# Row statistics of X taken in the stage that finishes the tiles, in pairs, and kept until the norm; scaled rows by VectorE and ScalarE in turns

## The chip, the cores and the metric

The kernel runs on one core of a Trainium2 chip. The metric is device time in microseconds: the median of 3 runs of the kernel before is 3111.99 us (3111.59 to 3112.34). The five engines are TensorE (PE, with its weight loads PEld), VectorE (DVE), ScalarE (ACT), GpSimd (POOL) and SyncE (SP).

## What is computed

A transformer of four layers, L0 to L3, over x of 128 sequences x 32 positions x 128 features in f32. Each layer adds three blocks to x, each of a normalized x, and most blocks begin with

```python
def _layernorm(x, axis=-1, eps=1e-05):
    m = jnp.mean(x, axis=axis, keepdims=True)
    v = jnp.var(x, axis=axis, keepdims=True)
    return (x - m) / jnp.sqrt(v + eps)

x = x + _L0_xattn_ref(_layernorm(x, axis=-1), ctx_1024, ctx_1024, ...)   # "x0"
x = x + _L0_attn_ref(_layernorm(x, axis=-1), ...)                        # rwkv, "a0"
x = x + _L0_ffn_ref(_layernorm(x, axis=-1), ...)                         # mixture of experts, moe0
...                                                                      # L1: x1, a1 (attn8), f1 (butterfly FFN)
...                                                                      # L2: x2, a2 (rglru), moe2;  L3: x3, a3, f3 (moe)
return x
```

Twelve norms in all: x0, a0, moe0, x1, a1, f1, x2, a2, moe2, x3, a3, f3. A norm takes mean and variance of each of the 4096 rows over its 128 features.

## The kernel before

X stays on the chip as 32 tiles (TILES) of 128 rows x 128 features (P = 128); GROUPS = 8 groups of GT = 4 tiles. The program is a chain of stages, and each is a block of one instruction stream per engine that is closed before the next begins. Inside a block the engines are ordered by semaphores only: `sig(name, n)` makes one, `then_inc` raises it, `wait_ge` waits.

**norm** (from L305) is the first stage of nearly every layer. VectorE goes through four quarters of 8 tiles: 8 `bn_stats` (L371), which leave six numbers a row, then six small operations on 128x8 (L373 to L381) for -mean and variance. POOL raises the variance to the power -0.5 (`rstd`, L350) and multiplies `nmr = mean * rstd` (L352) for the quarter. ScalarE scales the first NA groups of tiles as `X * rstd + nmr` (L416; NA is 5 or 6, and 2 in a norm with two gates), VectorE the remaining groups as `(X + mean) * rstd` (L395), after its statistics. TensorE transposes the four tiles of a group (L448), ScalarE (in norms without products VectorE too, L386) copies the transposed group out of PSUM (L422), and in a norm with products (`jobs`) TensorE multiplies it by weights (L463). Norms ahead of a mixture of experts also store the scaled rows, and the first of them adds the scaled rows back to X on POOL (L358).

The stages that finish tiles of X, one tile after the other:

- **attn16** (x0 and a3). A loop of steps over 32 tiles, written out by Python; `run(stages, depth)` appends depth steps, and the order of the code is the order on each engine. Per step VectorE reduces a maximum of the scores in PSUM (`mx`, L642), subtracts it (L643), transposes (L634, L651), sums and takes a reciprocal (L656); POOL builds masked keys (L504), normalizes `e` (L530) and, for the tile of five steps earlier, adds the result to X (L541).
- **xattn** (x1, x2, x3). 128 batches, four to a tile, in a loop with eight batches in its body and eight ahead of it (`run`). TensorE transposes probabilities (L1792, L1799), VectorE builds `a` from PSUM (L1954), reduces it (`oT`, L1944) and adds a finished tile to X (L1963); POOL multiplies `qb` (L1759), `PB` (L1767) and normalizes `sx` (L1774). TensorE's L1799 waits for the `a` of the batch before.
- **attn8** (a1). One tile to a step, two steps in the loop body; L1298 to L1331 are VectorE's part. POOL meanwhile runs the butterfly sums for the weights of the FFN that follows.
- **butterfly_ffn** (f1), through `experts`: TensorE's products, and VectorE's additions to X for each of the 8 groups.

`rwkv` (a0), `rglru` (a2) and `moe` (moe0, moe2, f3) call `norm` in the same way.

Of the kernel before, what the change touches and what calls it, by code (L numbers as in the profile page):

```python
# [53 lines left out]
for _n, _w in CONSTS.items():  # L54
# [11 lines left out]
           "var_ready", "rstd_ready", "stat_ready", "xn_ready", "xd_ready", "xnT_psum", "xnT_ready", "xnT_copied",  # L66
# [82 lines left out]
def program(nc, T, out):  # L149

    with ExitStack() as ctx:
# [17 lines left out]
        rstd = sb("rstd", [P, TILES])  # L169

# [10 lines left out]
        def w(name):  # L181
            return W[:, WAT[name], :]
# [122 lines left out]
        def norm(add_back=False, XN=None, fetch=None, jobs=(), gates=(), loading=False, logits=None):  # L305


            with ExitStack() as c2:
                QT = TILES // 4
                NA = (5, 6, 5, 6)[len(jobs)] if len(gates) < 2 else 2  # L310
                NC = NA if not jobs else GROUPS
                NP = 2 if jobs else 4
                order = list(range(GROUPS)) if jobs or gates else [0, 1, 2, 5, 3, 6, 4, 7]
                st = hold(c2, "stats", [P, TILES, 6])
                var, dif, nmr = (hold(c2, n, [P, TILES]) for n in ("var", "dif", "nmr"))
                nhalf = hold(c2, "nhalf", [P, QT])
                xn = hold(c2, "xn", [P, TILES, P]) if XN is None else XN
                var_ready, rstd_ready, stat_ready = (sig(n, 4) for n in ("var_ready", "rstd_ready", "stat_ready"))
                xa_ready, xd_ready = sig("xn_ready", NA), sig("xd_ready", GROUPS - NA)
                xnT_psum = sig("xnT_psum", GROUPS)  # L320
                xnT_act, xnT_dve = sig("xnT_ready", NC), sig("xnT_copied", GROUPS - NC)
# [5 lines left out]
                def wait_normed(eng, g):  # L327

                    eng.wait_ge(*(xa_ready(g + 1) if g < NA else xd_ready(g - NA + 1)))

                def wait_turned(eng, g):

                    eng.wait_ge(*(xnT_act(g + 1) if g < NC else xnT_dve(g - NC + 1)))
# [12 lines left out]
                def _(pool):  # L346
                    for q in range(4):
                        qs = slice(q * QT, (q + 1) * QT)
                        pool.wait_ge(*var_ready(q + 1))
                        pool.tensor_tensor(rstd[:, qs], var[:, qs], nhalf[:], ALU.pow).then_inc(rstd_ready.sem, 1)  # L350
                        pool.wait_ge(*rstd_ready(q + 1))
                        pool.tensor_tensor(nmr[:, qs], mean[:, qs], rstd[:, qs], ALU.mult).then_inc(stat_ready.sem, 1)  # L352
# [10 lines left out]
                def _(dve):  # L363
                    st_ = Steps(dve, sig, "dve_step")
                    st_.count(dve.memset(nhalf[:], -0.5))
                    for q in range(4):
                        qs = slice(q * QT, (q + 1) * QT)
                        if loading and q % 2 == 0:
                            dve.wait_ge(*x_loaded[q // 2](1))
                        for t in range(q * QT, (q + 1) * QT):  # L370
                            st_.count(dve.bn_stats(st[:, t:t + 1, :], X[:, t:t + 1, :]))  # L371
# [10 lines left out]
                                                 op0=ALU.mult, op1=ALU.add).then_inc(var_ready.sem, 1)  # L382
# [5 lines left out]
                    for k in range(GROUPS):  # L388
                        if NA + k < GROUPS:
                            if k == 2 and not jobs:  # L390
                                turned(NC)
                            dve.wait_ge(*rstd_ready((NA + k) // 2 + 1))
                            for j in range(GT):
                                t = (NA + k) * GT + j
                                ins = dve.tensor_scalar(xn[:, t, :], X[:, t, :], mean[:, t:t + 1], rstd[:, t:t + 1],  # L395
                                                        ALU.add, ALU.mult)
                                if j < GT - 1:
                                    st_.count(ins)
                            ins.then_inc(xd_ready.sem, 1)
# [1815 lines left out]
```

## Time and profile before

| | us |
|---|---|
| median of 3 runs | 3111.99 (3111.59 to 3112.34) |
| span of the profiled execution | 3109.3 |
| TensorE busy | 2512.4 (81%) |
| VectorE busy | 2181.0 (70%) |
| ScalarE busy | 1837.4 (59%) |
| POOL busy | 1778.5 (57%) |

The shares are means over stages with different limits, so the tables below are read stage by stage. In a table of windows each line is a stretch from:to in us, its length, the busy time of each engine with its count of instructions, then PEclk, the mean granted clock of TensorE (1.00 is 2.4 GHz, 0.50 is 1.2 GHz). A timeline line has start, duration, engine, line and operation, output <- inputs with shapes, how many instructions in a row, and in brackets the engine's idle time before and what ended it. A line of waits has the total, the number of times, and the longest. A line of a source view has the shortest, median and longest duration in ns.

### The profile page before, as it was taken

The page shows a single profiled execution, that of the slowest core. Times are in us where ns is not written, and L with a number is a line of the kernel's source. Part 1 is how long each engine was busy: PE and PEld are TensorE (multiplying, and loading weights), DVE is VectorE, ACT ScalarE, POOL GpSimd, SP SyncE. Part 2 cuts the span into 40 slices and gives each one's busy share as a digit, 9 for nine tenths or more (in the row PEclk, how much of TensorE's full clock was granted, in tenths as well). Part 3 has the DMA queues.
Part 4 walks back from the last instruction along what each step waited for, and adds up shares of the span by engine and source line. Part 5 has one row for each costly group of instructions (what it writes and reads, how often), then busy time and mean ns, then how long its engine had stood idle before and what let it go on. Part 6 is the DMA issues. An engine that isn't in the chain of part 4 may idle for free. (4 is left out here: it accounts for less than half of the span.)

```text
span 3109.3 us, 102666 instructions
## 1 busy us (share of the span) xinstructions
PE 2512.4 (81%) x30014; PEld 1987.5 (64%) x30015; DVE 2181.0 (70%) x7908; ACT 1837.4 (59%) x5857; POOL 1778.5 (57%) x1942
## 2 busy tenths in 40 slices
PE   4964789489999879888999982489669999979571
PEld 2843777367777678766777751477547777758551
DVE  5978522478888868727888887642279999979525
ACT  3841244279999733348999975124358888857220
POOL 1822377457777654026777762047547777748271
PEclk9975699799999989899999996579889999999585
DMA  2002355411111130003333310135534544500132
GB/s 103 3 1 108 96 154 152 116 41 39 41 39 41 29 130 0 0 1 79 79 79 78 78 43 1 65 108 155 145 86 115 115 117 114 115 4 3 55 106 67
DMA packets 195908, 225.55 MB, mean 73 GB/s; under 512 B 24899, under 2 KB 166211, under 8 KB 194724
## 3 DMA queue, kind: packets, MB, share of 16 engines
q1 hardware_dynamic: 183076, 197.57, 24.2%
q0 software_dynamic: 12672, 25.98, 3.1%
q8 instruction: 85, 1.39, 0.2%
q14 instruction: 75, 0.61, 0.1%
HBM read 201.69 MB, written 21.76 MB: 72 GB/s over the span
## 5 line engine op out<-in xcount | busy, mean ns | idle before, releaser
L1774 POOL TENSOR_TENSOR sx<-sx,rs 128x1028 f32<-128x1028 f32 x384 | 731.9, 1906 | 283.0 <-DVE rs L1922 282.8
L1867 ACT ACTIVATE sx<-sx,nm 128x257 f32<-128x257 f32 x1536 | 771.4, 506 | 116.0 <-DVE nm L1910 115.5
L1910 DVE CUSTOM_DVE_ANT_0 sx<-bank,rows 128x257 f32<-128x257 f32 x1024 | 410.9, 421 | 52.3 <-PE bank L1857 48.0
L1577 ACT ACTIVATE hT<-bank,B 128x128 f32<-128x128 f32 x714 | 206.1, 368 | 278.8 <-PE bank L1545 274.9
L350 POOL TENSOR_TENSOR rstd<-var,nhalf 128x8 f32<-128x8 f32 x48 | 79.1, 1647 | 407.6 <-DVE var L381 407.6
L1867 ACT ACTIVATION_READ_ACCUMULATOR sx<-sx,nm 128x1 f32 x1536 | 290.3, 189 | 0.0
L1857 PE MATMUL bank<-kT,qb 32*128 32x257 f32 x3072 | 278.7, 428 | 0.0
L1929 DVE COPY pt<-bank 128x512 f32<-128x512 f32 x384 | 263.6, 686 | 1.8 <-PE bank L1792 1.6
L1811 PEld LDWEIGHTS bank<-W,ct 128*128 128x128 f32 x1536 | 218.4, 192 | 57.5 <-DVE nm L1910 22.5
L1792 PE MATMUL bank<-C,sx 128*128 128x128 f32 x1536 | 251.7, 286 | 2.7 <-POOL sx L1774 2.6
L1603 DVE TENSOR_TENSOR yb<-bank,b2s 128x128 f32<-128x128 f32 x159 | 46.4, 292 | 292.1 <-PE bank L1558 288.8
L1841 PE MATMUL bank<-pt,vs 128*32 128x128 f32 x6144 | 245.5, 277 | 4.6 <-ACT pt L1876 4.6
L1805 PE MATMUL bank<-ct,W 128*128 128x257 f32 x768 | 234.8, 388 | 16.9 <-DVEq L1897 15.3
L1811 PE MATMUL bank<-W,ct 128*128 128x128 f32 x1536 | 240.7, 280 | 6.8 <-DVE nm L1910 2.5
L1792 PEld LDWEIGHTS bank<-C,sx 128*128 128x128 f32 x1536 | 160.8, 141 | 130.4 <-issue 69.2
L1799 PE MATMUL bank<-C,sx 128*128 128x128 f32 x1536 | 233.8, 275 | 0.0
L1910 DVE CUSTOM_DVE_ANT_0 sx<-bank,maskq 128x257 f32<-128x257 f32 x512 | 206.5, 423 | 29.0 <-PE bank L1857 27.1
L1876 ACT COPY pt<-bank 128x512 f32<-128x512 f32 x384 | 218.5, 569 | 8.7 <-PE bank L1799 8.6
L1558 PE MATMUL bank<-W,hT 128*128 x1428 | 213.9, 292 | 11.4 <-issue 6.2
L1545 PE MATMUL bank<-xT,W 128*128 128x128 f32 x1428 | 213.8, 293 | 0.3
L1558 PEld LDWEIGHTS bank<-W,hT 128*128 128x128 f32 x1428 | 183.1, 199 | 31.4 <-issue 29.3
L1759 POOL TENSOR_TENSOR qb<-QT,C 128x128 f32<-128x128 f32 x384 | 154.8, 404 | 66.4 <-PE bank L1857 35.2
(383 smaller groups left out, 5700.0 us busy)
## 6 DMA issues: line engine op xcount, KB each, us to landing
ct<-in_ctxT SPq DMA_DIRECT2D x384, 128.5 KB
W<-in_L_w SPq DMA_DIRECT2D x159, 256.0 KB
rows<-rows_x SPq DMA_DIRECT2D x256, 128.5 KB
keep<-rows_keep SPq DMA_DIRECT2D x128, 128.5 KB
yg<-copy_outs SPq DMA_DIRECT2D x40, 256.0 KB
token_rows<-XN SPq DMA_DIRECT2D x24, 256.0 KB, 2.3
W<-in_L_w SPq DMA_DIRECT2D x1, 6144.0 KB, 16.9
W<-in_L_w SPq DMA_DIRECT2D x39, 128.0 KB
```

The lines of the kernel that those rows point to most:

```text
L1558: ins = pe.matmul(B[6 + q][:, 0:P], hT[:, q, c * P:(c + 1) * P], W2[:, bass.ds(e, 1), c, :].rearrange("p e n -> p (e n)"), start=(c == 0), ...
L1774: pool.tensor_tensor(sx[:, j, :, 0:KEYS], sx[:, j, :, 0:KEYS], rs[:, j, :].unsqueeze(2).to_broadcast([P, 4, KEYS]), ALU.mult).then_inc(p_r ...
L1792: ins = pe.transpose(B[6][:, h * P:(h + 1) * P], sx[:, j, h, 0:P], ident)
L1799: ins = pe.transpose(B[7][:, h * P:(h + 1) * P], sx[:, j, h, P:2 * P], ident)
L1805: pe.matmul(B[4][:, 0:KEYS], w(name + "_k"), ct[j][:], start=True, stop=True).then_inc(k_psum.sem, 1)
L1811: ins = pe.matmul(B[5][:, c * P:(c + 1) * P], ct[j][:, c * P:(c + 1) * P], w(name + "_v"), start=True, stop=True)
L1841: ins = pe.matmul(B[7][32 * h:32 * h + 32, 2 * P:3 * P], vs[:, j8, c * P + 32 * h:c * P + 32 * h + 32], pt[:, q, c, h * P:(h + 1) * P], st ...
L1857: pe.matmul(B[h][:, 0:KEYS], qb[p, q].rearrange("p j s -> p (j s)"), kT[p, q, :], start=True, stop=True, tile_position=(32 * h, 0)).then_i ...
L1867: ins = act.activation(sx[:, j, h, 0:KEYS], sx[:, j, h, 0:KEYS], ACT.Exp, bias=nm[:, j, h:h + 1], scale=-1.0, accum_out=sm[:, j, h:h + 1])
L1876: act.copy(pt[:, q, 1, :], B[7][:]).then_inc(pT2_ready.sem, 1)
L1910: dve.tensor_tensor_reduce(sx[:, j, h, 0:KEYS], B[h][:, 0:KEYS], add, -1.0, 3.0e38, ALU.add, ALU.min, nm[:, j, h:h + 1]).then_inc(s_summed ...
L1929: dve.tensor_copy(pt[:, q, 0, :], B[6][:]).then_inc(pT_ready.sem, 1)
```

## The change

The row statistics of X get a class of their own, `Rows(carried)`. For seven norms (a0, a1, f1, x2, a2, a3, f3) `carried` is 30: the stage before takes the statistics of tiles 0 to 29 in pairs, as they are finished, and keeps mean, variance, `rstd` and `nmr` in buffers that last. The norm itself takes only those of tiles 30 and 31, with the six small operations as before on 128x2. The other five norms use `Rows(0)` and keep their four quarters. `nhalf`, `var` and `nmr` become lasting buffers; `nhalf` is set once.

```diff
+        class Rows:
+            def __init__(self, carried):
+                self.carried = carried
+                self.first = carried // 2
+                self.rest = [(carried, TILES)] if carried else [(q * TILES // 4, (q + 1) * TILES // 4) for q in range(4)]
+                self.parts = [(2 * k, 2 * k + 2) for k in range(self.first)] + self.rest
...
+        def measure(dve, rows, tile, slot):
+            if not isinstance(tile, int):
+                dve.sem_inc(sig.sems["dve_passed"], 1)
+            dve.bn_stats(pair_st[:, slot:slot + 1, :], X[:, bass.ds(tile, 1), :]).then_inc(rows.measured.sem, 1)
+        def gather_pair(dve, rows, tile):
+            dve.wait_ge(*rows.measured(tile + 2))
...
+            dve.bn_aggr(pair_mv[:, 0, :], pair_st[:, 0, :]).then_inc(rows.gathered.sem, 1)
+            dve.bn_aggr(pair_mv[:, 1, :], pair_st[:, 1, :]).then_inc(rows.gathered.sem, 1)
+        def keep_pair(dve, rows, tile):
+            dve.wait_ge(*rows.gathered(tile + 2))
+            dve.tensor_scalar(mean[:, bass.ds(tile, 2)], pair_mv[:, :, 0], -1.0, None, ALU.mult)
+            dve.tensor_scalar(var[:, bass.ds(tile, 2)], pair_mv[:, :, 1], EPS, None, ALU.add).then_inc(rows.var_ready.sem, 1)
+        def root_pair(pool, rows, tile, pair):
+            pool.wait_ge(*rows.var_ready(pair + 1))
+            pool.tensor_tensor(rstd[:, bass.ds(tile, 2)], var[:, bass.ds(tile, 2)], nhalf[:, 0:2], ALU.pow).then_inc(rows.rstd_ready.sem, 1)
+        def shift_pair(pool, rows, tile, pair):
+            pool.wait_ge(*rows.rstd_ready(pair + 1))
+            pool.tensor_tensor(nmr[:, bass.ds(tile, 2)], mean[:, bass.ds(tile, 2)], rstd[:, bass.ds(tile, 2)], ALU.mult)\
+                .then_inc(rows.stat_ready.sem, 1)
```

In the norm a string says which engine scales each group (D VectorE, A ScalarE) and which copies it; VectorE's scaling becomes `X * rstd + nmr` and so waits for `nmr`:

```diff
-                NA = (5, 6, 5, 6)[len(jobs)] if len(gates) < 2 else 2
-                NC = NA if not jobs else GROUPS
+                if st_rows.carried:
+                    by_act = ("DADADADA", "DADADADA", "DADDADDA", "DADAADAA")[len(jobs)] if len(gates) < 2 else "DDDDDDDD"
+                else:
+                    by_act = ("AAAAADDD", "AAAAAADD", "AAAAADDD", "AAAAAADD")[len(jobs)] if len(gates) < 2 else "AADDDDDD"
+                if jobs:
+                    turned_by = "AAAAAAAA"
+                elif st_rows.carried:
+                    turned_by = "ADADADAD"
```

Where the stages take the work. In attn16, VectorE at the end of its step (its depth goes from 1 to 4) and POOL at the end of its own (depth 5 to 7):

```diff
+                        u = t - 6
+                        if ok(u) and u < next_rows.carried:
+                            dve.wait_ge(*x_added(u + 1))
+                            measure(dve, next_rows, u, u % 2)
+                            if u % 2 == 1:
+                                gather_pair(dve, next_rows, u - 1)
+                                keep_pair(dve, next_rows, u - 1)
...
+                        u = t - 8
+                        if ok(u) and u % 2 == 1 and u < next_rows.carried:
+                            root_pair(pool, next_rows, u - 1, u // 2)
+                        if ok(u - 1) and u % 2 == 0 and u - 1 < next_rows.carried:
+                            shift_pair(pool, next_rows, u - 2, u // 2 - 1)
```

In xattn (`r_` is the batch in the body of eight), VectorE after its reduction of `oT` and ahead of `a`, POOL at the end of its step; `run` writes out 16 steps ahead of the loop instead of 8:

```diff
+                        if r_ == 3 and x_past(x, 17):
+                            root_pair(pool, next_rows, tile0, pair)
+                        if r_ == 4 and x_past(x, 17):
+                            shift_pair(pool, next_rows, tile0, pair)
...
+                        if r_ % 4 == 0 and ok(x - 12):
...
+                                dve.wait_ge(*x_added(tl + 1))
+                                measure(dve, next_rows, tl, (r_ - 12) // 4 % 2)
...
+                        if r_ == 1 and x_past(x, 17):
+                            gather_pair(dve, next_rows, tile0)
+                        if r_ == 2 and x_past(x, 17):
+                            keep_pair(dve, next_rows, tile0)
```

In attn8 VectorE does `measure` for tile t - 2 at the end of its step, and `gather_pair` and `keep_pair` once a pair is complete; POOL does all roots and shifts in a loop behind its butterfly. In `experts` VectorE does the same for the tiles of a group after the additions of the next, with the last pair behind the last addition, and POOL runs its loop behind the additions of the bias row.

## Rows read from the trace of the kernel before

**Rows 1.** The page's first line: span of the profiled execution.

```profile
span 3109.3 us, 102666 instructions
```

**Rows 2.** Table of windows, the norm ahead of attn8 (a1).

```profile
core 0: us, PE busy (x) PEld busy (x) DVE busy (x) ACT busy (x) POOL busy (x), PEclk, DMA share, GB/s
...
1080.10:1096.60 16.50, 8.10 (x32) 5.86 (x32) 14.37 (x72) 10.30 (x25) 7.39 (x8) 0.53 0.14 39
...
```

**Rows 3.** Timeline of the norm ahead of rglru (a2), all engines.

```profile
...
1851.16 1.64 DVE L371 BATCH_NORM_STATS2 stats<-X 128x6 f32<-128x128 f32 x8
...
1853.48 0.17 DVE L381 SCALAR_TENSOR_TENSOR var<-var,dif 128x8 f32<-128x8 f32 x1
...
1857.38 1.11 PE L448 MATMUL bank<-C,xn 128*128 128x128 f32 x4 [6.90 <-ACT xn L416]
...
1859.82 3.62 PE L463 MATMUL bank<-XNT,W 128*128 128x512 f32 x4
...
1860.76 6.24 DVE L395 TENSOR_SCALAR xn<-X,mean,rstd 128x128 f32<-128x128 f32 x24
1860.92 1.76 POOL L350 TENSOR_TENSOR rstd<-var,nhalf 128x8 f32<-128x8 f32 x1 [0.48 <-DVE var L381]
...
1863.89 1.88 PE L463 MATMUL bank<-XNT,W 128*128 128x512 f32 x4
...
```

**Rows 4.** Tables of windows: xattn x2, attn16 x0, attn16 a3, attn8, butterfly FFN.

```profile
1450.00:1800.00 350.00, 348.32 (x4246) 262.44 (x4242) 308.08 (x1258) 331.97 (x1152) 275.11 (x314) 1.00 0.36 79
...
90.00:170.00 80.00, 75.40 (x1807) 66.65 (x1804) 74.18 (x151) 65.48 (x172) 67.55 (x81) 1.00 0.01 3
2790.00:2870.00 80.00, 78.58 (x1888) 69.17 (x1889) 76.27 (x159) 56.58 (x157) 71.69 (x85) 1.00 0.01 3
...
1140.00:1200.00 60.00, 54.96 (x1546) 50.72 (x1536) 49.51 (x119) 20.11 (x50) 58.82 (x46) 1.00 0.00 0
...
1318.80:1380.50 61.70, 59.00 (x328) 42.38 (x328) 8.28 (x38) 22.95 (x33) 9.85 (x8) 0.97 0.00 1
...
```

**Rows 5.** Timeline of one tile of attn16 a3, VectorE and POOL.

```profile
...
2822.45 0.63 DVE L642 TENSOR_REDUCE mx<-bank 128x16 f32<-128x512 f32 x1
2822.61 1.05 POOL L530 TENSOR_TENSOR e<-e,sm 128x512 f32<-128x512 f32 x1 [0.27 <-DVE sm L656]
...
2823.62 0.45 POOL L541 TENSOR_TENSOR X<-X,yb 128x128 f32<-128x128 f32 x1
...
```

**Rows 6.** Source view of L629; timeline of the norm of moe0, VectorE, then POOL.

```profile
L629 DVE TENSOR_SCALAR bvh<-C,V x2: 215/630/1045, 66.4 to 2777.9; 128x4 f32<-128x4 f32 x2
...
264.03 4.00 DVE L395 TENSOR_SCALAR XN<-X,mean,rstd 128x128 f32<-128x128 f32 x4 [0.76 <-POOL rstd L350]
...
264.23 8.61 POOL L358 TENSOR_TENSOR X<-X,XN 128x512 f32<-128x512 f32 x7
...
```

**Rows 7.** Waits of VectorE in xattn x2; timeline there, POOL and others.

```profile
DVE a L1954 <- PE bank L1841: 24.5, 52, 0.6
...
1504.36 1.91 POOL L1774 TENSOR_TENSOR sx<-sx,rs 128x1028 f32<-128x1028 f32 x1 [0.73 <-DVE rs L1922]
...
1509.65 0.34 DVE L1954 SCALAR_TENSOR_TENSOR a<-bank,V,C 128x128 f32<-128x128 f32 x1
1509.71 0.41 POOL L1767 TENSOR_TENSOR PB<-sx,C 128x128 f32<-128x128 f32 x1
...
1510.27 0.60 PE L1799 MATMUL bank<-C,sx 128*128 128x128 f32 x4
...
```

**Rows 8.** Source view of L1329; waits of VectorE in attn8 from 1215 us.

```profile
L1329 DVE TENSOR_TENSOR e<-e,mx x32: 424/425/1508, 1114.3 to 1297.8; 128x256 f32<-128x256 f32 x32
...
DVE vt L1298 <- PE bank L1225: 6.5, 14, 0.5
...
```

**Rows 9.** Groups of instructions (page, and lines by form): POOL's power and product.

```profile
L350 POOL TENSOR_TENSOR rstd<-var,nhalf 128x8 f32<-128x8 f32 x48 | 79.1, 1647 | 407.6 <-DVE var L381 407.6
...
L352 POOL TENSOR_TENSOR nmr<-mean,rstd 128x8 f32<-128x8 f32 x48 | 9.8, 205 | 3.8
...
```

More of the change, by code:

```diff
@@ L346, in _ @@
                 def _(pool):
[L347 to L352, printed above, removed]
+                    for q, (a, b) in enumerate(st_rows.rest):
+                        k = st_rows.first + q
+                        pool.wait_ge(*st_rows.var_ready(k + 1))
+                        pool.tensor_tensor(rstd[:, a:b], var[:, a:b], nhalf[:, 0:b - a], ALU.pow).then_inc(st_rows.rstd_ready.sem, 1)
+                        pool.wait_ge(*st_rows.rstd_ready(k + 1))
+                        pool.tensor_tensor(nmr[:, a:b], mean[:, a:b], rstd[:, a:b], ALU.mult).then_inc(st_rows.stat_ready.sem, 1)
                     if add_back:
@@ L386, in turned, with evict @@
                         dve.tensor_copy(XNT[:, g * GW:(g + 1) * GW], B[at % NP][:]).then_inc(xnT_dve.sem, 1)
[L388 to L399, printed above, removed]
+                    def evict(k):
                         for j in (0, 2):
@@ L963, in _ @@
                             pool.tensor_tensor(yg, yg, base.unsqueeze(1).to_broadcast([P, GT, P]), ALU.add).then_inc(x_based.sem, 1)
+                        for k in range(next_rows.first):
+                            root_pair(pool, next_rows, 2 * k, k)
+                            shift_pair(pool, next_rows, 2 * k, k)
                 def over_experts(eng, body):
@@ L1205, in _ @@
                     st_.close()
+                    with pool.Fori(0, next_rows.first) as k:
+                        root_pair(pool, next_rows, k * 2, k)
+                        shift_pair(pool, next_rows, k * 2, k)
                 @block.tensor
@@ L1679, in xattn @@
                 QT = sb2("QT", [P, TILES * P])
-                norm(jobs=[(QT, w(name + "_q"), XNT, v(name + "_bq" if bias else "zero"), 8 ** -0.5)])
+                norm(st_rows, jobs=[(QT, w(name + "_q"), XNT, v(name + "_bq" if bias else "zero"), 8 ** -0.5)])
                 ct = [sb2("ct", [P, KEYS]) for _ in range(4)]
@@ L1712, in xattn, with run @@
                 block = c2.enter_context(nc.Block())
-                def run(eng, stages, steps=None, per=0):
-                    for x in range(U):
-                        stages(x, x, 0, lambda b: 0 <= b < N)
-                    with (steps.loop(1, N // U, per) if steps else eng.Fori(1, N // U)) as i:
+                def run(eng, stages):
+                    for x in range(2 * U):
+                        stages(x, x % U, x // U, lambda b: 0 <= b < N)
+                    with eng.Fori(2, N // U) as i:
                         for r_ in range(U):
@@ L1722, in run, with x_past @@
                         stages(x, x % U, x // U, lambda b: 0 <= b < N)
+                def x_past(x, first):
+                    return not isinstance(x, int) or x >= first
                 @block.sync
@@ L1996, in _ @@
                         dve.tensor_copy(W2[:, 0].rearrange("p c n -> p (c n)"), B[0][:])
-                experts(1, 4, X, None, None, None, None, ready=(W1, W2, B1), base=both[:])
+                experts(next_rows, 1, 4, X, None, None, None, None, ready=(W1, W2, B1), base=both[:])
         def norm_affine_add(Y):
```

164 lines of the change are left out of this document (114 added, 50 removed).

## The prediction

> **What bounds the kernel now.** One core runs some thirty stages one after the other, each closed before the next begins, and the page's chain of waits covers only the last of them. So I read by stage: first the tables of windows over the stages, then the timelines of the places that change, then the rows that price an instruction. The profiled execution spans 3109.3 us [rows 1], 2.7 us below the median of the runs, 3111.99 us; I add 2.7 us to the profiled sum. About 0.2% (6.2 us) is what a measurement can tell from no change.
>
> A norm is bound by its beginning. In the one ahead of attn8 [rows 2] VectorE is busy 14.4 of 16.5 us, TensorE 8.1, and TensorE's work comes late. [rows 3] shows why, in the norm ahead of rglru: the statistics of tiles 0 to 7 begin at 1851.16 and take 1.64 us, the sixth of the small operations ends at 1853.65, POOL's power (1.65 us [rows 9]), its product and ScalarE's scalings follow one by one, and the first transposes start at 1857.38, 6.2 us after the first statistics. TensorE was idle for 6.90 us by then; afterwards it works through eight groups at its own pace.
>
> The stages that receive the work are bound otherwise [rows 4]. In the attn16 layers x0 and a3 VectorE is busy 74.2 and 76.3 of 80 us: it sets the pace. In xattn TensorE does (348.3 of 350); VectorE has 12% idle, POOL 21%. In attn8, while POOL does its butterfly, POOL is full (58.8 of 60) and VectorE busy 49.5. The butterfly FFN is TensorE's, VectorE does 8.3 us in 61.7.
>
> **The change, part by part.** Seven of the twelve norms (a0, a1, f1, x2, a2, a3, f3) get the statistics of 30 tiles from the stage before. The other five keep their work; their scalings on VectorE wait for POOL's 0.2 us product more, beside TensorE's work: nothing.
>
> (1) *The start of a norm, a gain.* Left are two bn_stats (0.205 us apart by 1.64 us for eight, and 0.28 for the last: 0.5), the six small operations (1852.80 to 1853.65: 0.85) and four scalings of group 0 on VectorE at 0.26 (24 in 6.24 us) [rows 3]: 2.4 us to the first transpose instead of 6.2, while ScalarE scales group 1. The power for tiles 30 and 31 hides behind groups 0 to 6. Saved 3.8 us, seven times: 27 us. Bounds: 24, if each loses 0.4 to a signal between engines; 41, if the clock gains too (below).
>
> (2) *A pair of tiles on VectorE.* Two bn_stats, two bn_aggr, two tensor_scalar on 128x2. The trace has no bn_aggr; the nearest rows are the small operations, 0.17 us each and 0.09 apart [rows 3]; half or twice that would shift a pair by 0.1 us. In the even tile 0.21 us. In the odd one: bn_stats 0.28, 0.03 to its signal, both bn_aggr 0.26, 0.03: the first tensor_scalar can start at 0.60; the second 0.09 later, the next work 0.08 after that: 0.76. With nothing in the way 0.97 us a pair.
>
> There is something in the way. [rows 6]: a tensor_scalar of 128x4 takes 0.215 us at one place, where POOL is idle, and 1.045 us at the other, beside POOL's tensor_tensor; four tensor_scalars of 128x128 take 4.00 us under POOL's seven additions back to back (8.61 us, 1.23 each), against 1.04 by [rows 3]. So about one gets through for each POOL instruction that ends. Not everything is held: the 24 scalings from 1860.76 keep 0.26 us each while POOL's power runs from 1860.92 for 1.76 us [rows 3], and the reduction at 2822.45, which reads PSUM, ends after 0.63 us in the middle of a POOL multiplication [rows 5]. So of the new instructions the two tensor_scalars that keep a pair are what can be held, by POOL's tensor_tensors. The Trainium skill, "SBUF — State Buffer", Who interferes with whom, has a VectorE instruction that uses both ports and a GpSimd instruction lock each other out for a whole instruction; by that the keep would be held as the 128x4 was, and this trace agrees (0.215 against 1.045 us). "VectorE: DVE Perf Modes", Mode 2×_2P, gives both ports to a single-source operation in SBUF whose outermost dimension is even, as two columns are; no row shows 128x2, and if it were not so the first rival below would hold.
>
> (3) *attn16, x0 and a3.* Take the slot of the next reduction, 2822.45, as zero [rows 5]. POOL normalizes e from +0.16 to +1.21 and adds to X from +1.17 to +1.62. The first tensor_scalar, ready at +0.60, waits until +1.21, the second for the addition, until +1.62; both are through at about +1.75 and the reduction starts at +1.83. With 0.21 of the even tile a pair costs 2.04 us. VectorE's idle time [rows 4] is 5.8 us in 25 tiles of x0 (151 instructions, six a tile), 0.46 a pair, and 3.7 in 26 of a3, 0.28; all absorbed, 15 x 1.58 = 24 and 15 x 1.76 = 26 us. Bounds for both: nothing held, 15 x (0.51 + 0.69) = 18; all held and nothing absorbed, 61. I stay with 50, since the row of 128x4 is the nearest in size. The wait for x_added looks back at an addition of a step earlier: nothing. Behind it VectorE's next reduction is queued, for which the scores of the next tile wait; that is in the sum. POOL's power and product, 0.75 us a pair (below), fit its idle time: 12.4 and 8.3 us in 80 now, more once a step is longer.
>
> (4) *xattn, three times.* The statistics stand ahead of the wait before a (24.5 us in 52 batches [rows 7]): hidden. The keep falls just ahead of the a at 1509.65, which had no idle time before it. POOL's PB runs from 1509.71 to 1510.12, so a starts about 1510.2 and ends 1510.53; the TensorE instruction that waits for such an a stood at 1510.27: 0.3 us, once in eight batches, as TensorE has no idle time to make it up. 3 x 15 x 0.3 = 13 us; bounds 0 (all taken in by a's 0.47 us of wait a batch) and 3 x 15 x 0.8 = 36 (held as long as the 128x4).
> The price of a power on 128x2: known are 1647 ns for 128x8 and 205 for a product of that shape [rows 9]. The excess by columns gives 0.2 + 1.44 x 2/8 = 0.55 us; ends 0.2 and 1.65. I take 0.55, as nothing in the rows says that the price is fixed. Queued behind it on POOL are qb, PB and the normalization, for which TensorE's transposes wait; POOL has 0.73 us idle ahead of that [rows 7], so 0.55 is covered, and the product, in the next step, too.
>
> (5) *attn8.* The same pair, at the end of a step. While POOL's butterfly runs, the first tensor_scalar is held 0.65 us on average, the second a whole instruction more, 1.4; VectorE shows such holds already (L1329, 0.42 us alone, up to 1.51) [rows 8]. 0.60 + 0.65 + 1.4 = 2.65, less 0.6 idle, over 7 to 8 pairs is 15; some of it only takes the place of the holds that exist: 12 (0 to 18). Afterwards POOL is idle and VectorE waits 0.46 us a tile anyway (6.5 in 14 [rows 8]): nothing. POOL's powers come after its butterfly: hidden.
>
> (6) *Ends of stages.* The last pair's power and product follow the last addition in x0 and a3, about 1 us each, and VectorE's last pair in the butterfly FFN, 2 us: 4. What else stands there lies under TensorE.
>
> Sum: -27 + 50 + 13 + 12 + 4 = +52 us. 3109.3 + 52 + 2.7 = 3164 us.
>
> **The rivals.** *Nothing is held*: 128x2 with a stride is not hindered as 128x4 was. For it: no row has that shape; against: 128x4 is close. Then attn16 18, xattn 3, attn8 1.5, ends 4: 26.5 against 27, so 3111.5 us; by the bounds of the gain and of what is absorbed 3104 to 3128.
>
> *Faster: nothing held, and TensorE keeps its full clock across the start of the norms.* Its 6.90 us of idle are followed by two products in 3.62 us, at the lower of its two levels (1.2 GHz); later two take 1.88, at 2.4 GHz [rows 3]. After the change it idles some 3 us. Should that keep the clock, a norm with products gains 1.74 us there and 0.53 for each of two groups of transposes (1.11 by the same ratio), 2.8 in all, five such norms 14: 41 against 26.5, 3097.5 us. It turns the sign beyond what can be told from none once it gives back 5.7 of the 14, but only where nothing is held. Against: TensorE idles all the same.
>
> *The power has a fixed price*, 1.65 us for two columns too. In xattn that exceeds POOL's 0.73 us by 0.9, and TensorE waits: 45 x 0.9 = 41 us more, 3205 us.
>
> **How the numbers follow.** Forecast 0.60 (its own range 3145 to 3185), nothing held 0.20, full clock 0.08, fixed power 0.12. Faster by over 0.2%: 0.08 and a seventh of "nothing held", 0.11; within: the better half of it, 0.12; slower 0.77. The range, 3104 to 3206, leaves out the full clock, the upper half of the fixed power and some of the ends.
>
> **What would show it.** Each of the seven norms has its first transposes 2.4 us after its first bn_stats; the two instructions of the keep are above 0.3 us in the mean in attn16, and its step is up by about 0.9 us a tile; eight batches of xattn take 0.3 us more; a power takes 0.5 to 0.6 us. I am wrong if the keep takes 0.17 us throughout, if attn16's step grows by less than 0.5 us, or if a norm gains under 3 us.

## The result and the profile after

The changed kernel takes 3143.73 us (median of 4 runs, 3142.39 to 3144.18) against 3111.79 us: a ratio of 1.01 (95% interval 1.0086 to 1.0114), 31.9 us slower. The forecast was 3164 us, +52. The profiled execution spans 3142.1 us against the 3109.3 of [rows 1].

The first table splits that difference by stage. A norm counts from its first statistics instruction to its last copy or eviction, a stage from the end of one norm to the start of the next; all from the timelines of the two profiled executions, in us.

| norm | the stage ahead of it: before, difference | the norm: before, difference | first transposes after its start: before, after |
|---|---|---|---|
| a0 | attn16 x0: 117.9, +12.6 | 28.4, -4.8 | 6.2, 2.4 |
| a1 | xattn x1: 446.3, -1.2 | 16.5, -5.4 | 6.3, 2.4 |
| f1 | attn8: 206.1, +19.7 | 16.1, -4.4 | 6.2, 2.4 |
| x2 | butterfly FFN: 61.6, +4.9 | 21.8, -3.3 | 6.2, 2.4 |
| a2 | xattn x2: 448.9, +0.9 | 28.7, -4.6 | 6.2, 2.4 |
| a3 | xattn x3: 457.5, +6.7 | 34.0, -3.9 | 6.2, 2.4 |
| f3 | attn16 a3: 106.8, +16.5 | 24.3, -4.4 | 6.2, 2.4 |

The seven norms give 30.7 us, the stages ahead of them take 60.2. Another 3.3 us lie where no statistics are moved: 1.8 in the stage behind moe0's norm (between 0.2 and 2.0 in the runs below, and not followed further) and 1.2 in that norm itself, where VectorE's scaling now waits for POOL's product; with the old form of the scaling, in the last run below, the 1.2 are gone.

The norm ahead of rglru in the timeline after, to be read beside [rows 3]:

```profile
1873.52 0.48 DVE L428 BATCH_NORM_STATS2 stats<-X 128x6 f32<-128x128 f32 x2 [0.32 <-PEq L1784]
...
1874.65 0.16 DVE L438 SCALAR_TENSOR_TENSOR var<-var,dif 128x2 f32<-128x2 f32 x1
1874.72 2.39 DVE L444 TENSOR_SCALAR xn<-X,rstd,nmr 128x128 f32<-128x128 f32 x9
1874.89 0.73 POOL L406 TENSOR_TENSOR rstd<-var,nhalf 128x2 f32<-128x2 f32 x1 [7.70 <-DVE var L438]
...
1875.89 1.50 PE L520 MATMUL bank<-C,xn 128*128 128x128 f32 x5 [3.02 <-DVE xn L444]
```

The first transposes stand at +2.37 us instead of +6.22, TensorE's idle time ahead of them is 3.02 instead of 6.90, and the power on the last two tiles runs beside VectorE's scalings.

What the stages pay is seen in one step of attn16 a3 (timeline, VectorE and POOL; compare [rows 5]):

```profile
2861.84 0.25 DVE L733 RECIPROCAL sm<-sm 128x16 f32<-128x16 f32 x1
2862.01 0.23 DVE L329 BATCH_NORM_STATS2 pair_st<-X 128x6 f32<-128x128 f32 x1
...
2862.37 0.15 DVE L337 BATCH_NORM_AGGREGATE pair_mv<-pair_st 128x2 f32<-128x6 f32 x1
2862.56 0.68 DVE L342 TENSOR_SCALAR mean<-pair_mv 128x2 f32<-128x2 f32 x1
2863.15 0.16 DVE L343 TENSOR_SCALAR var<-pair_mv 128x2 f32<-128x2 f32 x1
2863.22 0.68 DVE L719 TENSOR_REDUCE mx<-bank 128x16 f32<-128x512 f32 x1
...
2862.17 1.05 POOL L602 TENSOR_TENSOR e<-e,sm 128x512 f32<-128x512 f32 x1
2863.17 0.45 POOL L613 TENSOR_TENSOR X<-X,yb 128x128 f32<-128x128 f32 x1
```

The first instruction of the keep takes 0.68 us and ends as POOL's normalization ends; the second follows at once and is through in 0.16, although POOL's addition starts beside it. Without the pair the reduction would start at 2862.01, as the statistics do; it starts at 2863.22.

Over the kernel (groups of instructions by form; columns as in [rows 9]):

```profile
L342 DVE TENSOR_SCALAR mean<-pair_mv 128x2 f32<-128x2 f32 x48 | 23.1, 481 | 1.5
L343 DVE TENSOR_SCALAR var<-pair_mv 128x2 f32<-128x2 f32 x48 | 7.6, 158 | 0.0
L348 POOL TENSOR_TENSOR rstd<-var,nhalf 128x2 f32<-128x2 f32 x48 | 33.8, 704 | 38.5 <-DVE var L343 38.5
```

The 48 are those of attn16, of the FFN and of the last pair of each xattn, where the tile's number is fixed in the code. In attn16 the first instruction is held in 26 of 30 pairs (0.68 us each), in the FFN, where POOL runs only powers and products, in none (0.17 us); the second is never held in these 48. The power on two columns takes 0.70 us.

### The profile page after: what moved, and what is told of

It is laid out like the page before. It is cut to its first block and busy times, and to the rows that moved or that the text cites. A ratio compares the mean times of both kernels' runs of the same rounds, so it can differ in the third digit from the quotient of the medians.

```text
span 3142.1 us, 103225 instructions
## 1 busy us (share of the span) xinstructions
PE 2533.3 (81%) x30014; PEld 1994.3 (63%) x30015; DVE 2230.7 (71%) x8234; ACT 1821.8 (58%) x5814; POOL 1817.8 (58%) x2110
## 5 line engine op out<-in xcount | busy, mean ns | idle before, releaser
L1666 PEld LDWEIGHTS bank<-W,hT 128*128 128x128 f32 x1428 | 183.2, 199 | 28.4 <-issue 25.9
L1653 PEld LDWEIGHTS bank<-xT,W 128*128 128x128 f32 x1428 | 187.6, 203 | 9.7 <-issue 3.6
```

The source lines that it names most:

```text
L1653: ins = pe.matmul(B[2 + q][:, c * P:(c + 1) * P], W1[:, (r_ - 1) % 4, c * P:(c + 1) * P], xT[:, q, :], start=True, stop=True)
L1666: ins = pe.matmul(B[6 + q][:, 0:P], hT[:, q, c * P:(c + 1) * P], W2[:, bass.ds(e, 1), c, :].rearrange("p e n -> p (e n)"), start=(c == 0), ...
```

## The experiments

Each compares the profiled execution with that of the kernel before, stage by stage as in the table, beside the timed runs. Differences of a stage are always against the kernel before, and ratios too, with their 95% interval. One profiled execution stands for each kernel, so a difference counts only where it exceeds what a stage with unaltered code shows from run to run: +12.3 to +12.7 us in the x0 layer, +15.6 to +16.5 in a3, +3.9 to +5.3 in the FFN, +5.8 to +7.9 in xattn x3. In attn8 that spread is wide: with the changed kernel's own code there it stands at +11.6 (three places moved), +14.0 (x3's keep moved), +19.7 (the changed kernel) and +21.2 us (the old division).

### Three places moved

```diff
@@ attn16, VectorE: the keep one step later, after pt's transpose, ahead of the sum over e
+                        u = t - 7
+                        if ok(u) and u % 2 == 1 and u < next_rows.carried:
+                            keep_pair(dve, next_rows, u - 1)
...
-                                keep_pair(dve, next_rows, u - 1)
@@ experts: the block that measures group g - 1 ahead of group g's wait for down_psum; xattn, POOL:
-                        if r_ == 3 and x_past(x, 17):
+                        if r_ == 6 and x_past(x, 17):
                             root_pair(pool, next_rows, tile0, pair)
-                        if r_ == 4 and x_past(x, 17):
+                        if r_ == 7 and x_past(x, 17):
                             shift_pair(pool, next_rows, tile0, pair)
```

> All instructions of the changed kernel, three of its places moved. In attn16 the two instructions of the keep stand one step later, ahead of the sum over e, where POOL waits for the reciprocal and is idle; in the butterfly FFN the statistics of a group stand ahead of the next group's additions instead of behind them; in xattn POOL's power stands three steps later (r_ 6) and the product after it (r_ 7). Theory: what attn16 pays is the hold of the first keep instruction (0.68 us beside POOL's normalization), so the step of a pair loses 0.55 us, 15 pairs: the x0 stage falls from +12.6 us against before to about +4.5, a3 from +16.5 to about +8.5. Rival: the hold only takes the place of a wait that comes back elsewhere in the step: both stay within 3 us. FFN: two pairs of 0.95 us leave the end, +5.0 becomes +3.1. xattn x3: if POOL's power (0.70 us against about 0.7 of idle time) is what delays it, +6.7 becomes +1 to +2; if it is VectorE's own work (93% busy there), +6.7 stays. Sum by the theory 3120 us, by the rivals 3140.

In the last pair of each xattn this kernel takes power and product for tiles 29 and 30 instead of 28 and 29, which changes values and no work.

Measured: 3126.43 us, 1.0046 (1.0029 to 1.0063); the profiled execution was the fastest of the four, 3120.73. attn16 x0 +6.7 instead of +12.6, a3 +9.7 instead of +16.5, FFN +3.7 instead of +4.9 (hardly outside its spread), x3 +7.7 instead of +6.7 (inside it). The keep in the new place (timeline, VectorE, then POOL):

```profile
2851.72 0.33 DVE L342 TENSOR_SCALAR mean<-pair_mv 128x2 f32<-128x2 f32 x1
2851.96 0.15 DVE L343 TENSOR_SCALAR var<-pair_mv 128x2 f32<-128x2 f32 x1
...
2851.57 0.46 POOL L613 TENSOR_TENSOR X<-X,yb 128x128 f32<-128x128 f32 x1
2851.98 0.20 POOL L353 TENSOR_TENSOR nmr<-mean,rstd 128x2 f32<-128x2 f32 x1
```

Nothing was taken away, and the two layers lose 12.7 us: the hold was on the path, and the theory's 16 is near. It is not all gone: POOL's addition reaches into the new place, as here, and the first instruction takes 0.33 and 0.24 to 0.29 us in turns, not 0.17. In x3 the power moved for nothing: it isn't what x3 pays for.

### The keep on one column at a time

```diff
+            for j in range(2):
+                dve.tensor_scalar(mean[:, bass.ds(tile + j, 1)], pair_mv[:, j, 0:1], -1.0, None, ALU.mult)
+            for j in range(2):
+                ins = dve.tensor_scalar(var[:, bass.ds(tile + j, 1)], pair_mv[:, j, 1:2], EPS, None, ALU.add)
+            ins.then_inc(rows.var_ready.sem, 1)
```

> The changed kernel with the keep as four tensor_scalar on one column (128x1) instead of two on 128x2. If a tensor_scalar is held beside POOL only because two columns let it use a second port, one column isn't held: the first keep instruction falls from 0.48 us in the mean in attn16 and the FFN to under 0.2, attn16 loses 0.4 us a pair (0.53 of hold less 0.16 for two more instructions), 12 us in both layers, attn8 8 to 10 us: about 3122 us. Rival: any tensor_scalar from SBUF to SBUF is held, whatever its shape: the first of the four is held as before, the others cost 0.08 each, attn16 is 5 us longer: 3148 us.

Measured: 3132.6 us, 1.006 (1.0043 to 1.0077). Source views of the four:

```profile
L343 DVE TENSOR_SCALAR mean<-pair_mv x210: 130/147/163, 96.5 to 2908.9; 128x1 f32 x57, 128x1 f32<-128x1 f32 x48
L345 DVE TENSOR_SCALAR var<-pair_mv x210: 131/144/163, 96.6 to 2909.0; 128x1 f32 x57, 128x1 f32<-128x1 f32 x48
```

Of 420 instructions none takes more than 0.163 us, whatever POOL does, where those on two columns took up to 1.31. So the number of columns decides whether the instruction is held. The Trainium skill, "VectorE: DVE Perf Modes", Mode 2×_2P, gives the second port to a single-source operation in SBUF whose outermost dimension other than one is even, or odd and equal in source and target; two columns have such a dimension and one column has none. The trace agrees: 0.68 us in attn16 against 0.163 at most. attn16 falls to +7.7 and +11.3, 10.0 us for both, where 12 were expected. But attn8 stays at +19.0, inside the spread of the unaltered code: the 8 to 10 us that were expected there did not come back, so the hold is not needed for what attn8 pays.

### The old division of the scaling

```diff
-                    by_act = ("DADADADA", "DADADADA", "DADDADDA", "DADAADAA")[len(jobs)] if len(gates) < 2 else "DDDDDDDD"
+                    by_act = ("AAAAADDD", "AAAAAADD", "AAAAADDD", "AAAAAADD")[len(jobs)] if len(gates) < 2 else "AADDDDDD"
...
-                elif st_rows.carried:
-                    turned_by = "ADADADAD"
```

> The changed kernel with the old division of the scaling: ScalarE the first five or six groups and VectorE the rest, the old order and the old division of the copies; the statistics are still taken in the stage before. The seven norms gained 30.8 us, of which 7 x 3.87 = 27.1 is the earlier first transpose. Theory A: the other 3.7 us are TensorE's clock, which rises earlier, so the division doesn't matter much once all rows are ready: 3142 to 3146 us. Theory B: they are the division in turns, which lets the first groups come twice as fast: the norms without products (a1, f1) lose 1.5 us and more each, the sum is 3148 us or above.

Measured: 3140.66 us, 1.0083 (1.0066 to 1.01). The seven norms gain 31.9 us, with turns 30.7; a1 -5.4 either way, f1 -5.0 against -4.4. The division in turns brings nothing that can be measured; the gain belongs to the earlier beginning of the norms.

### attn8's keep on ScalarE

```diff
+            act.activation(mean[:, bass.ds(tile, 2)], pair_mv[:, :, 0], ACT.Copy, scale=-1.0)
+            act.activation(var[:, bass.ds(tile, 2)], pair_mv[:, :, 1], ACT.Copy, bias=EPS).then_inc(rows.var_ready.sem, 1)
...
-                            keep_pair(dve, next_rows, t - 3)
```

> The changed kernel with attn8's keep done by ScalarE (two copies of 128x2, one step later, ahead of its exponential) instead of VectorE. Theory: in the first half of attn8 the stage pays for the hold of the first keep instruction behind POOL's butterfly (1.22 us at 1157.00) and for the drops of TensorE's clock that come with it; both go, and 0.3 us a pair afterwards: the stage falls from +19.7 us against before to about +7, 3131 us. Rival: it is the added reading of statistics and the shift of VectorE's own multiplication (L1430, 1.50 us instead of 0.42) into POOL's instructions, which stays: the stage stays above +15, 3139 us or more.

Measured: 3124.3 us, 1.0043 (1.0026 to 1.006). The stage is at +1.6, far below the spread of the unaltered code and further down than the theory's +7. The first 16 steps of attn8 in tables of windows (columns as in [rows 2]), of the changed kernel, then of this one:

```profile
1123.80:1239.40 115.60, 96.55 (x2563) 90.48 (x2563) 91.64 (x237) 32.45 (x80) 75.86 (x68) 0.91 0.10 41
```

```profile
1123.40:1223.80 100.40, 88.80 (x2563) 82.33 (x2562) 81.65 (x222) 33.69 (x94) 76.85 (x68) 1.00 0.11 47
```

Before, they took 99.9 us. VectorE is busy 10 us less here and the steps are 15.2 us shorter, and TensorE keeps its full clock. The last 15 steps take 84.0 us, 86.9 in the changed kernel and 81.8 before. TensorE's waits for VectorE's copies of o in the two windows, of the changed kernel, then of this one:

```profile
PE bank L1363 <- DVE o L1405: 11.9, 7, 2.4
PE bank L1371 <- DVE o L1420: 2.0, 7, 0.6
```

Before, there were none in these steps. One column at a time leaves 6.7 us of them, and the runs with unaltered code have 6.9 to 11.9: the keep stands ahead of these copies in VectorE's order, and once in each pair TensorE waits for them.

### attn8's pair elsewhere in the step

```diff
                             dve.tensor_tensor(xt_, xt_, B[1][:, 0:P].unsqueeze(1), ALU.add).then_inc(x_added.sem, 1)
+                        u = t - 2
+                        if ok(u) and not (isinstance(u, int) and u >= next_rows.carried):
+                            dve.wait_ge(*x_added(u + 1))
+                            measure(dve, next_rows, u, q)
+                        if q == 1 and ok(t - 3):
+                            gather_pair(dve, next_rows, t - 3)
+                            keep_pair(dve, next_rows, t - 3)
                         if ok(t):
                             dve.wait_ge(*exp_ready(t + 1))
@@ and the same seven lines taken out at the end of the step
```

> The changed kernel with attn8's whole work on a pair (statistics, gathering, keep, all on VectorE) moved within the step: behind the addition to X and ahead of VectorE's wait for the exponential, instead of at the end of the step, ahead of the transpose of v for the next tile. One column instead of two took the hold away and left the stage at +19.0 us, the keep on ScalarE left +1.6. Theory of place: what costs is that 0.6 to 1.4 us stand in front of that transpose, for which TensorE's products wait, whereupon TensorE idles and its clock drops (21.9 us at the lower level in this stage, 4.2 before); elsewhere in the step the same work costs +3 to +6, 3129 us. Theory of time: VectorE has no room for it in the first half, wherever it stands: +12 or more, 3137 us.

Measured: 3137.28 us, 1.008 (1.0063 to 1.0097). The stage is at +14.6, the first 16 steps take 109.7 us, and between the first addition to X and the last TensorE spends 20.2 us at its lower level (21.9 in the changed kernel). The +3 to +6 of the theory of place did not come: +14.6 lies inside the spread of the unaltered code. TensorE no longer waits for the copies of o, but in these 16 steps 11.2 us for VectorE's transposed e (pt), against 5.8 before: the wait has moved with the work.

### Idle products for TensorE in attn8

```diff
+                        if filled and ok(u) and ok(t):
+                            for c in range(8):
+                                pe.matmul(B[1][:, 0:P], ident, w(f"a1_o{c % 4}"), start=True, stop=True)
```

> The changed kernel with eight idle products of 128x128 on TensorE (identity times a weight, into a bank that the real products then overwrite) in each of the first 16 steps of attn8, at the place where TensorE waits for the copies of o. The work on VectorE and POOL is as in the changed kernel. Theory: a good part of attn8's +19.7 us is TensorE's clock, which drops because TensorE idles (21.9 us at the lower level, against 4.2 before): the idle products, about 1 us a step, keep it busy; the lower level shrinks to under 8 us and the stage to +10 to +13, although TensorE has 16 us more to do; 3136 us. Rival: the clock is only a sign of the slower steps, and TensorE's added work lengthens them: +20 or more, 3144 us.

Measured: 3151.09 us, 1.012 (1.0104 to 1.0135). The lower level shrinks to 4.1 us, counted in the same way, but the stage is at +23.6. TensorE was full, 112.51 of 114.30 us, so this run says little. With three products:

> As with eight idle products, but three in each of the first 16 steps of attn8. With eight TensorE was full (112.5 of 114.3 us in those steps), so that they themselves set its pace, and the run did not tell what the clock costs. Three are about 0.5 us a step, 9 us on top of TensorE's 89 to 97 us. Theory: if the lower clock level is what lengthens the steps, they come back by 5 us or more (115.6 to 110 or less) where the lower level disappears; 3138 us. Rival: the clock follows the steps, and they stay at 113 to 118 us with or without the lower level; 3143 us.

Measured: 3139.24 us, 1.0083 (1.0066 to 1.01). The window of the first 16 steps:

```profile
1126.40:1237.20 110.80, 100.81 (x2648) 94.26 (x2647) 89.52 (x236) 31.92 (x79) 76.40 (x68) 0.98 0.08 33
```

The granted clock is 0.98 instead of 0.91, and the steps are at 110.8 us, 10.9 more than before. The 4.8 us that came back are less than the kernels with the very same code in attn8 differ by: 107.3 us in the run with three places moved, 108.3 in the one with x3's keep moved, 115.6 in the changed kernel and 115.9 with the old division. So the steps are long at nearly the full clock too, and the lower level alone does not make them so; how much of the 15.7 us is the clock's, this run doesn't tell, as the idle products take TensorE's time as well.

### x3: gathering and keep behind VectorE's break

```diff
-                        if r_ == 1 and x_past(x, 17):
+                        if r_ == 3 and x_past(x, 17):
                             gather_pair(dve, next_rows, tile0)
-                        if r_ == 2 and x_past(x, 17):
+                        if r_ == 3 and x_past(x, 17):
                             keep_pair(dve, next_rows, tile0)
@@ POOL: power at r_ 4, product at r_ 5
```

> The changed kernel with xattn's gathering and keep both moved to r_ 3 (from r_ 1 and 2), just ahead of an a for which VectorE waits 0.36 us on TensorE (2515.48), POOL's power and product to r_ 4 and 5. Theory: the x3 stage pays +6.7 us because the keep falls into a stretch in which VectorE works without a break (2511 to 2515 us), and moving POOL's power alone left it at +7.7; behind the break it pays +2 to +4. Rival: VectorE is so full in x3 (93%) that the place doesn't matter: +6 to +7. x1 and x2 stay within 1.5 us. Sum 3141 or 3144 us.

Measured: 3135.84 us, 1.0076 (1.006 to 1.0091). The x3 stage is at +3.1 instead of +6.7, x1 at -1.4, x2 at +1.2. From one addition to X to the second after it, which is eight batches, x3 takes 27.38 us before, 27.74 in the changed kernel and 27.47 here. In the changed kernel VectorE's timeline has no idle time around the keep:

```profile
2511.53 0.72 DVE L2062 TENSOR_REDUCE oT<-a 128x64 f32<-128x320 f32 x1
2512.16 0.25 DVE L342 TENSOR_SCALAR mean<-pair_mv 128x2 f32 x1
2512.32 0.16 DVE L343 TENSOR_SCALAR var<-pair_mv 128x2 f32 x1
2512.39 0.34 DVE L2082 SCALAR_TENSOR_TENSOR a<-bank,V,C 128x128 f32<-128x128 f32 x1
...
2515.48 0.35 DVE L2082 SCALAR_TENSOR_TENSOR a<-bank,V,C 128x128 f32<-128x128 f32 x1 [0.36 <-PE bank L1959]
```

The first idle time comes at 2515.48. What is put in before that point shifts `a`; of what is put behind it most is absorbed. This holds in x3 alone, which has one more VectorE instruction in every batch (L1937 before, L2055 after).

### Shorter first quarter, nothing carried

```diff
+                parts = [(0, 4), (4, 8), (8, 16), (16, 24), (24, 32)]
...
-                    for q in range(4):
+                    for q, (a, b) in enumerate(parts):
```

> The kernel before with its first quarter of statistics cut in two (tiles 0 to 3, then 4 to 7) in all twelve norms; nothing is carried from a stage to the next. Four statistics and six small operations take 1.75 us instead of 2.49, the power on 128x4 by the measured 0.70 us for two columns and 1.64 for eight about 1.0 instead of 1.64, the rest as before: first transposes 4.9 us after the start instead of 6.2, 1.3 us in ten norms and nothing in a1 and f1, where VectorE, busy 14.4 of 16.5 us, has 0.9 us more small operations: 3099 us. Rival: the later groups are delayed by the added operations as much as the first one gains: 3112 us.

Measured: 3113.88 us, 1.0002 (0.9993 to 1.0012). The first part of the norm ahead of rglru (a2; timeline):

```profile
1858.43 0.16 DVE L386 SCALAR_TENSOR_TENSOR var<-var,dif 128x4 f32<-128x4 f32 x1
...
1858.67 1.01 POOL L355 TENSOR_TENSOR rstd<-var,nhalf 128x4 f32<-128x4 f32 x1 [9.32 <-DVE var L386]
```

The power on four columns takes 1.01 us and the first transposes stand at +4.8 to +4.9, as expected. The gain is lost again: a0 -1.6, x0 -1.2, a2 -0.7, but x2 +2.3, x1 and x3 +0.8. Over all twelve norms that is -0.1 us. So the rival holds: the first group comes 1.4 us earlier, and nothing is gained; that the added operations hold the later groups back is the likely reason, not followed further.

### Eight tiles instead of thirty, and the parts put together

```diff
+                self.rest = [(carried, TILES)] if carried > 8 else [(8 * q, 8 * q + 8) for q in range(carried // 8, 4)]
...
+        rows_x0, rows_a0 = Rows(0), Rows(8)
```

and so for f1, x2 and f3; attn16's keep as in the first run, attn8's on ScalarE.

> Only the first quarter is taken ahead: for a0, f1, x2 and f3 the stage before measures tiles 0 to 7, and the norm takes the other three quarters as in the kernel before, with its old division of the scaling; a1, a2 and a3 keep 30 tiles. The attn16 keep stands in POOL's idle time, attn8's keep is ScalarE's. If what a norm gains is only its earlier beginning, eight tiles bring all of it: first transposes 2.0 us after the first statistics, 4 us saved in each of the four, and the stages pay 4 pairs instead of 15: x0 +1.8, a3 +2.6, attn8 +1, FFN 0. Sum against before: norms -17 -5.4 -4.6 -3.9 and moe0 +1.2, stages +5.4, xattn +8: about 3096 us. Rival: the later groups wait for their statistics, so that half of the four norms' gain is lost: 3104 us.

Measured: 3101.01 us, 0.9963 (0.995 to 0.9975). First transposes at +1.7 us. a0 -4.4, f3 -4.0, but x2 -2.8 and f1 -2.5: there ScalarE, which scales five or six groups one after the other, is next. The stages are at +1.8 (x0), +3.9 (a3), -3.8 (attn8), +1.8 (FFN); x3 still pays 5.8 for its 30 tiles. The -3.8 is no gain of the change: the next run has the same code in attn8 and +0.2.

```diff
+        rows_x0, rows_a0 = Rows(0), Rows(8)            # f1, x2: Rows(8); a1, a2: Rows(TILES - 2)
+        rows_x3, rows_a3 = Rows(0), Rows(0)            # f3: Rows(0)
...
+                            if old:                    # norms that carry nothing
+                                ins = dve.tensor_scalar(xn[:, t, :], X[:, t, :], mean[:, t:t + 1], rstd[:, t:t + 1], ALU.add, ALU.mult)
```

> The runs put together: a1 and a2 keep 30 tiles (the stage before hides them), a0, f1 and x2 keep 8, with the keep in POOL's idle time in attn16 and on ScalarE in attn8; a3, f3 and the five others take their statistics themselves, as in the kernel before, and scale as before. Against the kernel before: a0 -2.6, a1 -5.3, f1 -3 to -6, x2 -1, a2 -3, the rest 0: 3095 to 3099 us. Should the eight-tile norms lose what the a3 and f3 norms gave before, 3101 as with eight tiles and a3.

Measured: 3097.76 us (5 runs, 3096.84 to 3100.57), 0.9954 (0.9941 to 0.9968): faster than both kernels, 15.8 us below the kernel before (3113.53 beside it). a0 -4.2 with +1.1 in its stage, a1 -5.4 with -0.4, a2 -5.0 with +1.8, x2 -2.8 with +1.3, f1 -2.0 with +0.2; the x0 norm +1.3, and a3, f3, moe0, x1, moe2 and x3 within 0.7.

## Why the prediction was right in its direction and too high

The time lies in the stated range of 3104 to 3206 us, just under the forecast's own 3145 to 3185. That it comes so near is in part luck: the terms were too high by 33 us (attn16 with its ends 23, xattn 7, the norms 4) and too low by 14 (attn8 8, the FFN 3, the places without moved statistics 3), and the two offset each other.

**The start of a norm**: 27 us foreseen, 30.7 measured, within the bounds. The 2.4 us to the first transposes came as foreseen. The 3.8 us beyond 7 x 3.85 fit TensorE's clock, which rises earlier: in the window of the a2 norm the granted clock is 0.86 after, 0.78 before, in a1 0.72 against 0.53 [rows 2]. The run with the old division excludes that the turns bring them; the clock's part was only read from windows. Foreseen as nothing was the scaling's wait for the product in the other five norms: moe0's norm pays 1.2 us for it.

**attn16**: 50 us and 2 for the ends foreseen, 29.1 measured. The mechanism was right, shown by two runs that change nothing in attn16 but the place or the shape of the keep. Mis-sized was one term, the second tensor_scalar: it was taken to wait for POOL's next instruction, until +1.62 of the slot, and it slips through behind the first in 0.16 us. By the timeline above the reduction starts at +1.21 instead of +1.83 and in the even tile 0.15 later, a pair costs 1.36 instead of 2.04, and the same working gives 15 x (1.36 - 0.46) = 13.5 and 15 x (1.36 - 0.28) = 16.2 us; measured, with the ends, 12.6 and 16.5. The row of four scalings in 4.00 us [rows 6] had suggested one instruction for each of POOL's; these were of 128x128. The prediction had named a step longer by less than 0.5 us a tile as a sign of being wrong: from one reduction of mx to the second after it x0 takes 7.33 us instead of 6.42, 0.46 a tile, and a3 7.33 instead of 6.12, 0.60. In x0 the sign came up, for this term.

**xattn**: 13 us foreseen as 0.3 per eight batches in each layer; measured -1.2, +0.9 and +6.7. In x1 and x2 the keep is held in only 3 of 30 pairs, and its work is hidden. In x3 it costs 0.36 us per eight batches, 5.4 in 15, but for another reason than the one given: VectorE has no break there. The other 1.3 us of x3's 6.7 lie ahead of the stage's first addition to X, where no statistics are taken yet; the last run, which takes none in x3, has 0.7 there. The prediction took the share of VectorE from x2 [rows 4] for all three. The power, foreseen at 0.55 us, takes 0.70 and is hidden: moving it changed nothing.

**attn8**: 12 us foreseen, 19.7 measured, and here the step itself failed twice. "Afterwards nothing" was wrong: once POOL's butterfly is through, a step with gathering and keep takes 6.04 us instead of 5.45 and the one between 5.57, 5.1 us in the last 15 steps, and TensorE, which had been without a break, waits 0.66 us for VectorE's copies of o:

```profile
1265.93 0.75 PE L1353 MATMUL bank<-kT,qT 64*32 64x32 f32 x64
1267.34 0.82 PE L1363 MATMUL bank<-W,o 128*128 128x128 f32 x5 [0.66 <-DVE o L1405]
```

And in the first half the hold, on which the 12 us rested, came about as foreseen, some 9.7 us above the shortest times of the two instructions, and yet taking it away does not give the time back. Both instructions of the keep wait behind POOL's butterfly in four pairs, and in one more the first alone waits (timeline, VectorE, then POOL):

```profile
1170.50 1.24 DVE L342 TENSOR_SCALAR mean<-pair_mv 128x2 f32 x1
1171.65 1.30 DVE L343 TENSOR_SCALAR var<-pair_mv 128x2 f32 x1
...
1170.41 1.30 POOL L1174 TENSOR_TENSOR td<-D,wd 128x512 f32<-128x512 f32 x1
```

Without it the stage is at +19.0, with the pair elsewhere at +14.6, with the clock restored at +17.7, all inside the +11.6 to +21.2 of the unaltered code; only without the keep on VectorE does it fall out of that spread, to +1.6. What the runs show in the hold's place is TensorE's wait: with the keep on VectorE it waits 7 to 12 us in those steps for the copies of o (11 for the transposed e where the pair stands elsewhere), on ScalarE 2, before not at all; with three idle products a step 2 as well, but there TensorE has more to do. Why a keep of some 0.3 us a pair of its own costs 7 to 15 us in those steps against the run without it (100.4 us) stays open, as does why the very same code took between 107.3 and 115.9 us for them. As the timed runs of one kernel, too, lie up to 10 us apart (3133.14 to 3142.94 with the old division), it can be a difference between executions as well as between kernels.

**Ends of stages**: 2 us foreseen in the FFN, 4.9 measured. Behind the last additions stand three pairs, not one, as the group before is measured only after them (timeline of VectorE; the middle is left out), and POOL's power and product for the last: 3.9 us more than before from the last addition to the norm. The rest fits TensorE's clock, 0.94 in the mean of the stage against 0.97 [rows 4], but no run separates it.

```profile
1400.12 0.89 DVE L1146 TENSOR_TENSOR X<-bank,X 128x128 f32<-128x128 f32 x4 [0.80 <-PE bank L1092]
1400.92 0.48 DVE L329 BATCH_NORM_STATS2 pair_st<-X 128x6 f32<-128x128 f32 x2
...
1403.68 0.16 DVE L343 TENSOR_SCALAR var<-pair_mv 128x2 f32<-128x2 f32 x1
1405.24 0.29 DVE L428 BATCH_NORM_STATS2 stats<-X 128x6 f32<-128x128 f32 x1 [1.40 <-PEq L1023]
```

**The rivals.** "Nothing is held" is excluded by the 0.68 us of the keep in attn16 against 0.163 at most on one column. A full clock across the start of a norm did not come: TensorE still starts at the lower level in each of the seven, in five of them for a shorter time (the granted clock rises 7.7 us into the a2 norm instead of 12.5) and in f1 and f3 until the norm's end. The power has no fixed price: 0.70, 1.01 and 1.65 us for two, four and eight columns.

## What to carry to other kernels

Work that is moved out of a short stage into a long one must be costed in the step of the receiving stage, at the place where it stands there: the same pair cost nothing in one loop and 1.1 us in another. Take along only what the first group needs: eight tiles brought most of what thirty did in three norms of four and about half of it in f1, at a quarter to two fifths of the price (x0 +1.8 against +6.7 with the keep at the same place, a3 +3.9 against +9.7, FFN +1.8 against +4.9). Where VectorE shares its time with POOL, a tensor_scalar on one column, an instruction placed in POOL's idle time, or ScalarE escape the hold.

## What the runs showed of the hardware

A tensor_scalar on two columns is held until POOL's tensor_tensor ends (0.68 us beside the normalization, up to 1.31 in attn8), one on a single column never (0.163 us at most in 420). ScalarE's copies of two columns in attn8 take 0.20 to 0.22 us in all 30. POOL's power is an exception: the ten first instructions of a keep that start beside one take 0.17 us. Of the 105 pairs on two columns of the changed kernel the first is held for more than 0.3 us in 35; in 31 of these the second slips through behind it, in 4, all beside the butterfly, it is held too. In the run with x3's keep moved the second alone is held in 14 of x3's 15 pairs (0.37 us); what decides no run shows. bn_aggr on 128x6, 0.14 to 0.18 us, keeps its time beside the same POOL instruction. The Trainium skill, "SBUF — State Buffer", Who interferes with whom, says that an instruction of VectorE with one input in SBUF and outside the two-port modes does not contend with GpSimd; bn_aggr and the single columns agree.
